# Unread products on TensorE in three waits of a convolution and WKV kernel

### What is the reference?

```python
def _gn(v, G=32, eps=1e-05):          # group norm over 3 channels x 56 x 56
    ...
    return ((g - m) / jnp.sqrt(s + eps)).reshape(v.shape)

x = x + _L0_conv_ref(_gn(x), w3, w5, w7)      # depthwise 3x3, 5x5, 7x7 on 32 channels each
# _L1_conv_ref(_gn(x), ...): tokens xs = (B, 3136, 96)
    k, v, r = xs @ Wk.T, xs @ Wv.T, xs @ Wr.T
    x_fwd = wkv_scan(real_w, u, k, v)          # recurrence over the 3136 tokens
    x_bwd = flip(wkv_scan(real_w, u, flip(k), flip(v)))
    h = sigmoid(r) * 0.5 * (x_fwd + x_bwd)
    h = layernorm_over_channels(h) * ln_g + ln_b
    out = h @ Wo.T
x = x + out
```

### What does the change do?

17 fillers more are written into TensorE's list around the second image's second statistics (filler.1.0 to 1.16), 6 more ahead of the first mean1, and 25 products of a new step, warm, around the last image's receptance products: 7 after the second of them, 10 after the last projection of the third image, 8 between the first residual product and the first centre product. A warm product is a filler that writes another bank and waits on no semaphore. No other step changes its place, and no other engine's list changes.

```diff
--- before.py
+++ after.py
@@ -271,14 +271,15 @@
     gate.2.11 quotient.2.13 quotient.3.0 gate.2.12 quotient.3.1 gate.2.13 quotient.3.2-11 asked.3
 """
 PE_ORDER = """
-    filler.0.0-9 mean1.0 filler.0.10-11 negated.0 filler.0.12-13 square1.0 filler.0.14-16 scales.0 filler.0.17-27
+    filler.0.0-9 filler.0.30-35 mean1.0 filler.0.10-11 negated.0 filler.0.12-13 square1.0 filler.0.14-16 scales.0 filler.0.17-27
     convolve.0.0-2 mean1.1 convolve.0.3 negated.1 convolve.0.4 transposes.0 convolve.0.5-7 square1.1
     convolve.0.8-9 scales.1 convolve.0.10-15 parts.0.0-1 convolve.1.0 mean2.0 output.0 filler.0.28 square2.0
     convolve.1.1 values.0.0 bias.0 keys.0.0 convolve.1.2 values.0.1 keys.0.1 values.0.2 keys.0.2 convolve.1.3
     keys.0.3 convolve.1.4 values.0.3 keys.0.4 convolve.1.5 values.0.4 keys.0.5 convolve.1.6 values.0.5
     convolve.1.7 values.0.6 keys.0.6 convolve.1.8 receptance.0.0 convolve.1.9 receptance.0.1-2 mean1.2
     receptance.0.3 convolve.1.10-11 receptance.0.4 negated.2 receptance.0.5-6 convolve.1.12-14 square1.2
-    convolve.1.15 filler.0.29 scales.2 parts.1.0-1 mean2.1 square2.1 convolve.2.0 bias.1 keys.1.0 convolve.2.1
+    convolve.1.15 filler.0.29 scales.2 filler.1.0-1 parts.1.0 filler.1.2-4 parts.1.1 filler.1.5-8 mean2.1
+    filler.1.9-14 square2.1 convolve.2.0 filler.1.15-16 bias.1 keys.1.0 convolve.2.1
     centre.0.0 values.1.0 variance.0.0 convolve.2.2 keys.1.1 convolve.2.3-4 residual.0.0 project.0.0 values.1.1
     keys.1.2 centre.0.1 values.1.2 keys.1.3 variance.0.1 convolve.2.5 mean1.3 convolve.2.6 centre.0.2 negated.3
     keys.1.4 variance.0.2 residual.0.1 square1.3 convolve.2.7 values.1.3 convolve.2.8 keys.1.5 scales.3 values.1.4
@@ -298,7 +299,8 @@
     keys.3.3 centre.2.2 values.3.2 variance.2.2 values.3.3 residual.2.1 centre.2.3 project.2.1 keys.3.4
     variance.2.3 residual.2.2 values.3.4 keys.3.5 project.2.2 values.3.5 centre.2.4 residual.2.3 variance.2.4
     project.2.3 keys.3.6 centre.2.5 residual.2.4 variance.2.5 values.3.6 project.2.4 centre.2.6 variance.2.6
-    receptance.3.0 residual.2.5 project.2.5 receptance.3.1-6 residual.2.6 project.2.6 residual.3.0 centre.3.0
+    receptance.3.0 residual.2.5 project.2.5 receptance.3.1 warm.3.0-6 receptance.3.2-6 residual.2.6 project.2.6
+    warm.3.7-16 residual.3.0 warm.3.17-24 centre.3.0
     residual.3.1-2 centre.3.1 variance.3.0 centre.3.2 variance.3.1-2 project.3.0 centre.3.3 variance.3.3
     project.3.1 centre.3.4 residual.3.3 project.3.2 variance.3.4 project.3.3 centre.3.5-6 project.3.4
     variance.3.5 breaches.3 variance.3.6 asked.3 project.3.5-6
@@ -950,6 +952,11 @@
                 pe.matmul(o_ps[:, 0:C_FIRST], cst[:, C_SPREAD:C_FIRST], cst[:, 0:C_FIRST],
                           start=True, stop=True)
 
+            def keep_warm(_, i):
+
+                pe.matmul(small_ps[:, 256:256 + C_FIRST], cst[:, C_SPREAD:C_FIRST], cst[:, 0:C_FIRST],
+                          start=True, stop=True)
+
             def filler_early(_, i):
                 pe.wait_ge(s_const, 16)
                 filler()
@@ -1132,7 +1139,7 @@
             work = {"transposes": transposes, "output": output_weights, "mean1": mean1, "negated": spread_mean1,
                     "square1": square1, "scales": spread_scales1,
                     "convolve": convolve, "filler": filler_early, "filler_s": filler_after_scales,
-                    "filler_b": filler_after_bounds, "parts": channel_parts, "mean2": mean2, "square2": square2, "bias": bias_and_bounds, "keys": keys,
+                    "filler_b": filler_after_bounds, "warm": keep_warm, "parts": channel_parts, "mean2": mean2, "square2": square2, "bias": bias_and_bounds, "keys": keys,
                     "values": values, "receptance": receptance, "centre": centre, "variance": variance,
                     "residual": residual, "project": project_out, "breaches": count_breaches}
             run(pe, work, PE_ORDER, guarded_start, guarded)
```

### Where does the old version spend its time?

The page is one execution under the profiler, slowest core; times in us unless marked ns, Lnnn a source line. Parts: engine busy times, 40 slices in busy tenths (PEclk is TensorE's granted clock), DMA queues, the critical chain, the costliest instruction groups (busy, mean ns, idle before and its releaser), DMA issues. The chain is left out here.

```text
span 323.3 us, 5147 instructions; the slowest of 8 cores (316.4 to 323.3 us)
## 1 busy us (share of the span) xinstructions
PE 287.2 (89%) x1600; PEld 173.0 (54%) x1600; DVE 284.7 (88%) x441; ACT 220.0 (68%) x409; POOL 166.9 (52%) x191
## 2 busy tenths in 40 slices
PE   5799998999958999989999999999898987747893
PEld 5699996577746645556766535457332322212230
DVE  3784443899999999999999999999999999989983
ACT  4269455665785675885899687568777688590982
POOL 0034462483196695868694685818097772142300
PEclk9859999999965799999999999999999999595998
DMA  7950435113352002122221010113100010000022
GB/s 175 305 159 7 140 107 191 43 28 113 90 150 107 2 23 76 31 91 67 73 74 34 2 55 21 49 37 93 49 21 21 22 43 23 21 18 4 1 85 74
DMA packets 14914, 22.04 MB, mean 68 GB/s; under 512 B 2336, under 2 KB 11552, under 8 KB 14880
## 3 DMA queue, kind: packets, MB, share of 16 engines
q1 hardware_dynamic: 14064, 21.03, 21.9%
q10 hardware_dynamic: 816, 0.60, 0.7%
HBM read 12.00 MB, written 4.82 MB: 52 GB/s over the span
## 5 line engine op out<-in xcount | busy, mean ns | idle before, releaser
L1355 DVE TENSOR_TENSOR_SCAN states<-decay_ps,states,terms 96x448 f32<-96x448 f32 x96 | 103.9, 1127 | 0.8
L1017 PE MATMUL conv_ps<-planes,wmat_hi 128*128 128x196 f16 x576 | 80.4, 253 | 0.0
L1017 PE MATMUL conv_ps<-planes,wmat_lo 128*128 128x196 f16 x288 | 72.8, 253 | 0.0
L1365 DVE SCALAR_TENSOR_TENSOR states<-terms,eu,states 96x896 f32<-96x896 f32 x56 | 64.0, 1166 | 0.1
L1017 PEld LDWEIGHTS conv_ps<-planes,wmat_hi 128*128 128x128 f16 x576 | 53.8, 99 | 18.0 <-issue 16.7
L880 POOL TENSOR_TENSOR yfirst<-states 96x448 f32<-96x448 f32 x28 | 32.9, 1183 | 43.4 <-ACT states L770 23.4
L882 POOL TENSOR_TENSOR states<-states 96x448 f32<-96x448 f32 x26 | 34.2, 1318 | 34.2 <-ACT states L770 34.2
L1023 PE MATMUL k_ps<-ring,wg 96*96 96x448 f32 x88 | 43.6, 578 | 2.9 <-ACT th L762 2.6
L1023 PE MATMUL v_ps<-ring,wg 96*96 96x448 f32 x80 | 43.4, 626 | 2.3 <-DMA ring<-xpix 1.2
L768 ACT ACTIVATE states<-states 96x448 f32<-96x448 f32 x56 | 31.7, 565 | 7.2 <-DVE states L1365 7.1
L861 POOL TENSOR_TENSOR planes<-xwin,planes 128x496 f16<-128x496 f32 (+2 forms) x24 | 27.9, 1166 | 12.1 <-ACT planes L735 12.0
(11 more groups left out here) (139 smaller groups left out, 446.0 us busy)
## 6 DMA issues: line engine op xcount, KB each, us to landing
xpix<-in_pix_dram SPq DMA_DIRECT2D x12, 392.0 KB, 5.4
out_dram<-res SPq DMA_DIRECT2D x28, 168.0 KB, 1.9
ring<-xpix SPq DMA_DIRECT2D x42, 98.0 KB
xwin<-in_win_dram SPq DMA_DIRECT2D x4, 496.0 KB, 3.8
xwin<-in_win_dram SPq DMA_DIRECT2D x4, 480.0 KB, 4.5
xwin<-in_win_dram SPq DMA_DIRECT2D x4, 464.0 KB, 4.7
ring<-xpix ACTq DMA_DIRECT2D x6, 98.0 KB
terms<-in_taps_dram SPq DMA_DIRECT2D x1, 320.0 KB, 8.8
```

Source lines behind the costliest of these rows:

```text
L1017: last = pe.matmul(conv_ps[t % 2][:, side * PLANE:(side + 1) * PLANE], tap, view[:, bh:bh + BI, bw:bw + BJ], start=(at == 0), stop=(at == ...
L1355: dve.tensor_tensor_scan(state[:, buf(n, g), skip:size], aw.broadcast_to([C, size - skip]), pixels(term, n, g, 1, skip), first, ALU.mult, ...
L1365: dve.scalar_tensor_tensor(both, pixels(terms, n, g, pair=True), eu[:, 0:1], both, ALU.mult, ALU.add).then_inc(s_sums, 1)
```

### What were the times without the change?

| what | before |
|---|---|
| time, median of 3 runs (range) | 322.11 us (322.01 to 323.86) |
| profiled execution: time, span of the slowest core | 325.14 us, 323.3 us |
| busy share of the span: PE, DVE, ACT, POOL | 89%, 88%, 68%, 52% |
| DVE busy from 140 to 274 us | 132.04 us of 134 |
| granted TensorE clock of core 0: 12 to 16, 16 to 20, 20 to 24 us | 0.66, 0.50, 0.56 |
| the same of core 2 | 1.00, 1.00, 1.00 |
| core 0: 90 to 100, 100 to 104, 104 to 108 us | 0.59, 0.50, 0.50 |
| core 0: 275 to 280, 280 to 285, 285 to 290, 290 to 300 us | 0.61, 0.70, 0.98, 0.50 |

### What was predicted before the run?

VectorE was taken to set the pace through most of the kernel, a chain through TensorE the opening, and the slowest core the time. The sum was 322.1 - 4.5 - 1.3 = 316.3 us, 80% between 314.2 and 319.2 us.

### What happened to the run time?

The edit saved 0.95% of the run time.

The changed kernel takes 320.84 us (median of 14 runs, 319.11 to 333.04), the kernel before, over as many runs, 324.3 us. The ratio is 0.9905, 95% interval 0.9881 to 0.9929: about 3.1 us faster. The three runs known before the prediction had a median of 322.11 us; the larger set puts the same kernel 2.2 us higher. In both kernels the time is about 1.8 us above the span of the slowest core.

What follows compares the result with a forecast made beforehand.

Steps and rivals of the forecast that it cites:

- the opening's clock: Before the first convolution: six more fillers close TensorE's 1.99 us gap and bring cold cores to full clock, gaining about 4.5 us.
- The half clock's cost in the opening: Up to the first convolution, core 0 at half clock trails core 2 by 3.9 us, 0.9 us of it earlier input.
- The 4.5 us of the sum: Gain expected on the cold cores from full clock in the opening, subtracted whole from the kernel's time.
- The base: Time of the kernel before from which the expected gains were subtracted: 322.1 us.
- The end, forecast at 1.3 us: Last image's receptance products: full clock removes VectorE's 1.03 us idling for GpSimd and gives back about 1.0 to 1.5 us.
- The middle, priced at nothing: Second image's statistics: fillers in TensorE's wait gain nothing, since VectorE has scans to do meanwhile.
- The way to the other side: Opening: sixteen fillers at half clock end at 14.24 us, delaying the first mean 1.85 us, for 324.0 us.

### Why was the prediction wrong?

The prediction was 316.3 us with 314.2 to 319.2 us as its range, and a gain of 5.8 us. The kernel took 320.84 us and gained 3.1 us by the ratio, 3.5 us by the medians. The direction was right, the size was not: by the ratio the gain is 0.95% (0.71 to 1.19%), where over 1% had been given a chance of 0.87. Of the 4.5 us by which the time was missed, 2.2 us are the base and the rest is that a slow core's gain was taken for the kernel's.

- **The main cause of the gain: the opening's clock.** It was said that the cores with a half clock in the opening start their convolutions late, that six more fillers close the gap ahead of the first mean, and that this brings the clock up. So it is. In the profiled executions of the three kernels without the six fillers the clock fell to half in the opening on 17 of 24 cores, in the five with them on 3 of 40. Before, five of eight cores started their first convolution between 23.2 and 25.0 us, the others at 20.2 to 20.6 us; with the change all eight start between 20.5 and 21.1 us. With the six fillers alone the kernel took 321.57 us against 324.33 us, a ratio of 0.9921 (0.9891 to 0.995), while the 25 products in the last image alone gave 0.9952 and the 17 fillers in the second image's statistics alone 1.0018. The single gains add up to 1.3%, the whole change's is 0.95%; the intervals leave room for either, and as the slowest core sets each time they need not add up. The Trainium skill (TensorE: Matmul & The Clock Gate, "What's actually happening") says that the moment of the rise depends on where the first product lands in a free-running period of the activity monitor; the traces agree as far as they go: the same ten first fillers took 5.47 to 6.40 us on the eight cores before. The later fall, which made the 4.9 us between the cores' first convolutions, is another event.

- **A row read short.** The half clock's cost in the opening was put at 3.9 us less 0.9 us for earlier input, with core 0's fillers behind the scales ending at 24.22 us. That row was cut at 24 us: they took 5.94 us, and core 0's first convolution came at 25.03 us, 4.7 us behind core 2's. The 4.5 us of the sum need not hang on it: the 5.4 us between the two cores at the third receptance product, less the 0.9 us, give them too. Core 0's first fp16 planes were done at 23.55 us, and its first convolution came 1.48 us behind them, where it was 0.14 us on core 2: so 1.3 us of the delay was TensorE working off its own fillers at half rate. Whether fewer fillers there would do as well was not tried.

- **The step that failed: from one cold core's gain to the kernel's.** The sum took the 4.5 us that the cold cores should gain in the opening off the kernel's time. They were right for the core from which they were taken: its third receptance product in the last image was at 276.66 us, and with the change at 271.99 us (272.19 us on the slowest core). But the metric is the slowest of eight. Before, cores 1 and 7 had a full clock in the opening and ended at 317.9 and 318.2 us all the same. The forecast time less the 1.8 us by which it exceeds the span is 314.5 us, under the best core before (316.4 us). With the six fillers alone the slowest core's median span fell from 322.5 to 319.7 us: the term of 4.5 us was worth 2.8 us.

- **The base.** The 5.8 us were taken from a median of three runs, 322.11 us, while the profiled execution, from whose cores the terms came, had taken 325.14 us. Over 14 runs the kernel before has 324.3 us. This is 2.2 us of the 4.5 us by which the time was missed.

- **The end, forecast at 1.3 us.** The mechanism was right: the receptance products now run at full clock and VectorE no longer idles for GpSimd behind them, where it had idled 1.03 us on core 0. On four cores the last stretch, from the third receptance product to the end, fell from some 46.7 to 43.1 to 43.3 us, more than twice the forecast. On four of the eight the clock then fell at about 295 us, behind waits of 1.40 and 0.50 us between the output products: for 3.4 us on two of them (44.1 and 44.5 us), and for 10.2 us on the other two, where the stretch stayed 46.5 us, VectorE waiting 1.19 us for a product and 1.22 us for ScalarE on one. One of the last two is the slowest core, so the kernel gets 0.1 us of that term in the profile (46.6 to 46.5 us). With seven more products in these waits all eight cores had 43.2 to 43.6 us, and the ratio was 0.9872.

- **The middle, priced at nothing.** That no time is gained there was right: from 90 to 100 us VectorE was busy for 9.65 us or more either way. That nothing is lost was not. On 8 of 24 cores profiled with these 17 fillers the stretch from the first convolution to the third receptance product took over 252 us; of 40 cores without them none did, though one had 251.96 us. On five of the eight the fillers had moved the half clock to a later place, and VectorE waited 0.72 to 0.78 us for a value product there; on three ScalarE waited 1.27 to 1.44 us for the transfer of a window, and that the fillers cause this is not shown. Next to the six fillers in the opening, the 25 products in the last image and seven more at its end, the slowest core's median span was 316.0 us without the 17 and 318.2 us with them; the two kernels' intervals of the ratio (0.9803 to 0.9882, 0.9841 to 0.9903) overlap, and the 17 alone gave 0.9993 to 1.0043, so the size of the loss stays open.

- **The way to the other side** was a clock that stays at half through all sixteen fillers, for 324.0 us. On none of the 40 profiled cores with sixteen fillers did that happen: they took 6.85 to 8.51 us, not 10.24. The opposite did: with the six fillers alone, on one core they went at the full rate so early that they ended at 10.7 us, and the clock fell behind 1.47 us of idling.

### What carries over to other kernels?

Where cores run the same list and differ by some per cent, read the stretches of every core, not the slowest alone: a change that mends one stretch is worth what is left until the next core, which has bad luck elsewhere, sets the end. See what follows the products that hold the clock up: waits of 1.40 and 0.50 us left open behind them gave back 3 us of the last stretch here, on two of eight cores and so on the metric, and seven products in them kept it on all eight. Where VectorE is busy throughout, a faster TensorE gained nothing here (1.0018), and on five cores the half clock, moved later, held up a product that VectorE needed.

### What did the runs show of the hardware that wasn't expected?

- The last stretch mostly took one of a few lengths, 43.0 to 43.7, 45.2 to 45.6, or 46.4 to 47.2 us, by where the granted clock fell, and it could take the short one with no products added in the last image: in the three kernels without them 5 of 24 cores had 43.2 to 43.7 us there, against 16 of 24 at 43.0 to 43.6 us with the 25 products, and 16 of 16 at 43.2 to 44.0 us with the seven more.
- Sixteen fillers of the same shape took 6.85 us on one core and 8.51 us on another, by when their rate doubled; a number of fillers is no length of time. The granted clock of the profile read 1.00 from 4 to 12 us on core 0 before, though the ten fillers there took 0.64 us each: the half rate at the start is seen in the durations alone.
- One idle gap did not decide the clock. Idling of 1.47 us ahead of the first mean was followed by a half clock from 13.5 us on, and idling of 1.01 us on another core by one from 14.1 us on, but 2.42 us on core 7 of the kernel before was not, and its first convolution started at 20.60 us.
